# Answers' fetch, third layer norm and graph attention as one stage over the batch elements

### What does this kernel compute?

```python
def _layernorm(x, axis=-1, eps=1e-05):
    m = jnp.mean(x, axis=axis, keepdims=True)
    v = jnp.var(x, axis=axis, keepdims=True)
    return (x - m) / jnp.sqrt(v + eps)
...
def _L0_ffn_ref(x, Wr, br, W1, b1, W2, b2):      # 64 experts, top 2
    ...
    for e in range(E):
        h = jax.nn.relu(xf @ W1[e] + b1[e])
        y = h @ W2[e] + b2[e]
        out = out + combine[:, e:e + 1] * y
...
def _L1_attn_ref(inp, W, a):
    ALPHA = 0.01
    h = jnp.matmul(inp, W)
    ...
    f1 = jnp.einsum('bnf,f->bn', h, a1)
    f2 = jnp.einsum('bnf,f->bn', h, a2)
    e = f1[:, :, None] + f2[:, None, :]
    e = jnp.where(e > 0, e, ALPHA * e)
    attention = jax.nn.softmax(e, axis=-1)
    h_prime = jnp.matmul(attention, h)
    return jax.nn.elu(h_prime)
...
    h = _L0_tok_ref(x, ...)
    h = jnp.concatenate([h, txt], axis=1)
    h = h + _L0_attn_ref(_layernorm(h, axis=-1), ...)
    h = h + _L0_ffn_ref(_layernorm(h, axis=-1), ...)
    h = h + _L1_attn_ref(_layernorm(h, axis=-1), L1_attn_W, L1_attn_a)
    h = h + _L1_ffn_ref(_layernorm(h, axis=-1), ...)
```

### Which lines change?

The three blocks become one, `answers_attention`. The 72 fetches are the same and are issued at its start; each batch element has a semaphore of its own. VectorE weighs and adds, normalises and prepares batch element b + 1 between the `prob` tiles of batch element b: `combine` behind tile 0, `normalize` behind tile 1, `projected` behind tile 5, `row_max` behind tile 6, `heads` behind tile 7. TensorE takes the transposes, the projection, the `heads` rows and the two small steps of the largest `f2` behind its own tiles 2 to 6, and ScalarE the squares, the moves of the columns and the exponentials behind tiles 2 to 8. Of batch element 0 all this is done ahead of the first `prob` tile. The largest `f2` is found for one batch element at a time. The inverse root of the variance is made on VectorE with a shift, a subtraction from a constant and three Newton steps, in place of ScalarE's Sqrt, two reciprocals and a refinement. `hi` and `lo` have two copies in place of four. The weights of the experts are freed ahead of this block.

```diff
         run_experts(nc, c, c["moe"].table)
-        gather_answers(nc, c)
...
+        got = sb("got", [P, 2, N_TILES, D])
+        cen, sq = sb("ga_centered", [P, T_TILES, D]), sb("ga_squares", [P, T_TILES, D])
+        mean, var, rinv, part = (sb("ga_" + n, [P, T_TILES]) for n in ("mean", "var", "rinv", "part"))
+        part_i = sb("ga_part_i", [P, T_TILES], I32)
...
         top = sb("ga_top", [P, B])
-        hi = sb("ga_hi", [P, B, T])
-        lo = sb("ga_lo", [P, B, T])
+        hi = sb("ga_hi", [P, 2, T])
+        lo = sb("ga_lo", [P, 2, T])
...
+        PLAN = {2: ("cols0",), 3: ("cols1", "cols2"), 4: ("proj0", "proj1"), 5: ("heads", "most"), 6: ("top",)}
+        SUMS = {1: ("out0", "out1"), 2: ("out2",)}
+        order = ["wT", "rep"] + [f"{name}.0" for k in sorted(PLAN) for name in PLAN[k] if name != "heads"]
+        for b in range(B):
+            for k in range(T_TILES):
+                if b:
+                    order += [f"{name}.{b - 1}" for name in SUMS.get(k, ())]
+                if b + 1 < B:
+                    order += [f"{name}.{b + 1}" for name in PLAN.get(k, ()) if name != "heads"]
+        order += [f"out{q}.{B - 1}" for q in range(O_TURNS)]
+        turn = {name: n for n, name in enumerate(order)}
...
+        def place(name):
+            return ring[turn[name] % RING]
+
+        def emptied_of(name):
+            return emptied[turn[name] % RING]
+
+        def wait_filled(eng, name):
+            eng.wait_ge(filled, turn[name] + 1)
+
+        def wait_emptied(eng, name):
+            if turn[name] >= RING:
+                eng.wait_ge(emptied_of(name), turn[name] // RING)
+
+        def wait_read(eng, name):
+            eng.wait_ge(emptied_of(name), turn[name] // RING + 1)
...
+        def tiles(b):
+            return slice(b * T_TILES, (b + 1) * T_TILES)
...
+        @block.gpsimd
+        def _(pool):
+            pool.memset(got[:, :, T_TILES - 1::T_TILES, :], 0.0).then_inc(blank, 1)
+            pool.wait_ge(blank, 1)
+            for i in range(N_TILES):
+                n = last_rows(i % T_TILES)
+                for k in range(2):
+                    pool.indirect_dma_start(got[0:n, k, i, :], None, c["answers"],
+                                            bass.IndirectOffsetOnAxis(ap=slot[0:n, k, i:i + 1], axis=0))\
+                        .then_inc(fetched[i // T_TILES], 16)
...
+            pe.wait_ge(emptied_of("rep"), 1)
+
+            def columns(b, q):
+
+                pe.wait_ge(normed, b + 1)
+                wait_emptied(pe, f"cols{q}.{b}")
+                for j in range(OT):
+                    last = pe.transpose(place(f"cols{q}.{b}")[0:D, j * P:(j + 1) * P],
+                                        XN[:, b * T_TILES + q * OT + j, 0, :], ident[:, :])
+                last.then_inc(filled, 1)
+
+            def project(b, q):
+
+                first, past = H_TURNS[q]
+                wait_read(pe, f"cols{-(-past // OT) - 1}.{b}")
+                wait_emptied(pe, f"proj{q}.{b}")
+                for j in range(first, past):
+                    at = b * T_PAD + j * P
+                    last = pe.matmul(place(f"proj{q}.{b}")[:, (j - first) * WA:(j - first + 1) * WA],
+                                     XT[0:D, at:at + P], w[:, :], start=True, stop=True, skip_group_check=True)
+                last.then_inc(filled, 1)
...
+            def most_row(b):
+
+                pe.wait_ge(most_made, b + 1)
+                wait_emptied(pe, f"most.{b}")
+                pe.transpose(place(f"most.{b}")[0:1, 0:P], most[:, b:b + 1], ident[:, :]).then_inc(filled, 1)
+
+            def spread(b):
+
+                wait_read(pe, f"most.{b}")
+                wait_emptied(pe, f"top.{b}")
+                pe.matmul(place(f"top.{b}")[:, 0:1], ones_row[:, :], row_most[:, b:b + 1], start=True, stop=True)\
+                  .then_inc(filled, 1)
+
+            def prepare(b, k):
+
+                for name in PLAN.get(k, ()):
+                    if name[:4] == "cols":
+                        columns(b, int(name[4]))
+                    elif name[:4] == "proj":
+                        project(b, int(name[4]))
+                    elif name == "heads":
+                        heads(b)
+                    elif name == "most":
+                        most_row(b)
+                    else:
+                        spread(b)
...
-            heads(0)
-            pe.wait_ge(most_made, 1)
-            pe.wait_ge(read, 2 + H_TURNS)
-            pe.transpose(ps[0][0:B, 0:P], most[:, :], ident[:, :]).then_inc(most_turned, 1)
-            pe.wait_ge(diag_made, 1)
-            pe.matmul(ps[1][:, 0:B], ones[:, :], most_diag[:, :], start=True, stop=True).then_inc(most_spread, 1)
-            pe.wait_ge(topped, 1)
-
-            def finish(b):
...
+            for k in sorted(PLAN):
+                prepare(0, k)
             for b in range(B):
                 pe.wait_ge(heads_read, 2 * (b + 1))
                 for k in range(T_TILES):
@@ -1736,24 +1779,30 @@
                         last = pe.matmul(accs[b % 2][0:WA, q, 0:e - s], h[0:r, n, :], prob[0:r, n % 2, s:e],
                                          start=(k == 0), stop=(k == T_TILES - 1))
                     last.then_inc(used, 1)
-                    if b and k == 1:
...
-                    if b + 1 < B and k == 3:
-                        heads(b + 1)
-            finish(B - 1)
+                    if b:
+                        for name in SUMS.get(k, ()):
+                            finish(b - 1, int(name[3]))
+                    if b + 1 < B:
+                        prepare(b + 1, k)
+            for q in range(O_TURNS):
+                finish(B - 1, q)
 
         @block.scalar
         def _(act):
-            act.wait_ge(topped, 1)
...
+                act.wait_ge(heads_read, 2 * b + 1)
+                act.activation(lo[:, b % 2, :], lo[:, b % 2, :], ACT.Exp, scale=ALPHA - 1.0)
                 act.wait_ge(heads_read, 2 * (b + 1))
-                act.activation(hi[:, b, :], hi[:, b, :], ACT.Exp, scale=1.0 - ALPHA)
-                act.activation(lo[:, b, :], lo[:, b, :], ACT.Exp, scale=ALPHA - 1.0).then_inc(curves, 1)
+                act.activation(hi[:, b % 2, :], hi[:, b % 2, :], ACT.Exp, scale=1.0 - ALPHA)
+                act.activation(fac[:, 0, tiles(b)], f2[:, 0, tiles(b)], ACT.Exp, bias=tops[:, 0, b:b + 1])
+                act.activation(fac[:, 1, tiles(b)], f2[:, 1, tiles(b)], ACT.Exp, bias=tops[:, 1, b:b + 1])\
+                   .then_inc(curves, 1)
                 act.wait_ge(curves, b + 1)
 
+            square(0)
+            for q in range(O_TURNS):
+                move_columns(0, q)
             exps(0)
...
                         move_sums(b - 1)
-                    if b + 1 < B and k == 6:
-                        exps(b + 1)
                     if b and k == 5:
                         elu(b - 1)
+                    if b + 1 < B:
+                        if k == 2:
+                            square(b + 1)
+                        if k == 4:
+                            move_columns(b + 1, 0)
+                        if k == 5:
+                            move_columns(b + 1, 1)
+                            move_columns(b + 1, 2)
+                        if k == T_TILES - 1:
+                            exps(b + 1)
             move_sums(B - 1)
             elu(B - 1)
 
         @block.vector
         def _(dve):
             chain = Link(dve, c["dve_link"])
...
+            def combine(b):
+
+                here = rows[:, tiles(b), :]
+                dve.wait_ge(fetched[b], 16 * 2 * T_TILES)
+                for k in range(2):
+                    last = dve.tensor_tensor(got[:, k, tiles(b), :], got[:, k, tiles(b), :],
+                                             gate[:, k, tiles(b), None].to_broadcast([P, T_TILES, D]), ALU.mult)
+                chain(last)
+                for k in range(2):
+                    chain(dve.tensor_tensor(here, here, got[:, k, tiles(b), :], ALU.add))
+                chain(dve.tensor_reduce(mean[:, :], here, AX.X, ALU.add))
+                chain(dve.tensor_scalar(mean[:, :], mean[:, :], 1.0 / D, None, ALU.mult))
+                dve.tensor_tensor(cen[:, :, :], here, wide(mean), ALU.subtract).then_inc(centered, 1)
+
+            def normalize(b):
+
+                dve.wait_ge(squared, b + 1)
+                chain(dve.tensor_reduce(var[:, :], sq[:, :, :], AX.X, ALU.add))
+                chain(dve.tensor_scalar(var[:, :], var[:, :], 1.0 / D, EPS, ALU.mult, ALU.add))
+                chain(dve.tensor_scalar(part_i[:, :], var[:, :].bitcast(I32), 1, None, ALU.logical_shift_right))
+                chain(dve.tensor_scalar(rinv[:, :].bitcast(I32), part_i[:, :], -1.0, ROOT_GUESS, ALU.mult, ALU.add))
+                for _ in range(3):
+                    chain(dve.tensor_tensor(part[:, :], rinv[:, :], rinv[:, :], ALU.mult))
+                    chain(dve.scalar_tensor_tensor(part[:, :], part[:, :], -0.5, var[:, :], ALU.mult, ALU.mult))
```

(172 more changed lines are left out.)

51 lines of the change are left out of this document (12 added, 39 removed).

### Where does the old version spend its time?

The page is one execution under the profiler, slowest core; times in us unless marked ns, Lnnn a source line. Parts: engine busy times, 40 slices in busy tenths (PEclk is TensorE's granted clock), DMA queues, the critical chain, the costliest instruction groups (busy, mean ns, idle before and its releaser), DMA issues. The chain is left out here.

```text
span 4074.0 us, 180800 instructions
## 1 busy us (share of the span) xinstructions
PE 2867.1 (70%) x67049; PEld 2414.7 (59%) x67050; DVE 2585.6 (63%) x18704; ACT 2153.5 (53%) x16827; POOL 325.5 (8%) x668
## 2 busy tenths in 40 slices
PE   8599999999999999994455545455454545493376
PEld 3488888888888888884344444444444444483222
DVE  4677777777777777775565656565655656411377
ACT  1577777777777777773444444444444444110153
POOL 5000000000000000000000101010101010225200
PEclk9655555555555555555555555555555555555597
DMA  2494000000000000002000000000000000021000
GB/s 78 185 412 169 0 0 0 0 0 0 0 0 0 0 0 0 0 1 45 2 4 3 5 2 5 2 5 2 5 2 5 2 5 2 20 52 34 9 0 13
DMA packets 74883, 108.85 MB, mean 27 GB/s; under 512 B 54368, under 2 KB 60752, under 8 KB 65104
## 3 DMA queue, kind: packets, MB, share of 16 engines
q1 hardware_dynamic: 52017, 95.85, 6.6%
q10 hardware_dynamic: 17952, 4.46, 0.5%
q0 software_dynamic: 4608, 4.52, 0.5%
HBM read 19.10 MB, written 85.70 MB: 26 GB/s over the span
## 5 line engine op out<-in xcount | busy, mean ns | idle before, releaser
L559 PE MATMUL z_f_dec<-out_sub_dec,U 128*128 128x4 f16 x3303 | 265.9, 174 | 821.1 <-DVE out_sub_dec L615 819.4
L559 PEld LDWEIGHTS z_f_dec<-out_sub_dec,U 128*128 128x128 bf16 (+1 forms) x3303 | 174.4, 109 | 942.8 <-DVE out_sub_dec L615 942.8
L577 ACT ACTIVATE state_dec<-z_f_dec 128x4 f32<-128x4 f32 x1101 | 174.0, 158 | 695.4 <-PE z_f_dec L559 695.4
L559 PE MATMUL z_igo_bwd<-out_sub_bwd,U 128*128 128x4 f16 x9909 | 517.0, 166 | 3.2 <-issue 3.2
L559 PE MATMUL z_igo_fwd<-out_sub_fwd,U 128*128 128x4 f16 x9909 | 516.9, 166 | 0.0
L559 PE MATMUL z_igo_dec<-out_sub_dec,U 128*128 128x4 f16 x9909 | 511.1, 166 | 0.0
L597 DVE SCALAR_TENSOR_TENSOR cell_add_dec<-state_dec,c_half_dec 128x4 f32<-128x4 f32 x1101 | 180.7, 164 | 439.8 <-ACT state_dec L577 425.8
L559 PEld LDWEIGHTS z_igo_fwd<-out_sub_fwd,U 128*128 128x128 bf16 (+1 forms) x9909 | 448.4, 105 | 0.0
L559 PEld LDWEIGHTS z_igo_bwd<-out_sub_bwd,U 128*128 128x128 bf16 (+1 forms) x9909 | 444.4, 104 | 3.1 <-issue 3.1
L559 PEld LDWEIGHTS z_igo_dec<-out_sub_dec,U 128*128 128x128 bf16 (+1 forms) x9909 | 442.7, 105 | 0.0
L559 PE MATMUL z_igo_bwd<-out_rest_bwd,U 128*128 128x4 f16 x3303 | 330.0, 166 | 3.0 <-issue 3.0
(11 more groups left out here) (365 smaller groups left out, 9879.3 us busy)
## 6 DMA issues: line engine op xcount, KB each, us to landing
slots<-zeros SPq DMA_DIRECT2D x74, 1024.0 KB, 15.2
slot_rows<-slots SPq DMA_DIRECT2D x136, 32.0 KB, 1.7
answers<-res ACTq DMA_DIRECT2D x34, 128.0 KB, 2.0
gamma<-in_L_tok_d_gamma_batched SPq DMA_DIRECT2D x8, 512.0 KB, 7.7
expert_w<-in_L_ffn_W SPq DMA_DIRECT2D x1, 2048.0 KB
slots<-XN,slot POOLq DMA_INDIRECT x72, 2.2
got<-answers,answer_slot POOLq DMA_INDIRECT x72, 2.4
x_rows<-in_x SPq DMA_DIRECT2D x4, 256.0 KB, 7.2
```

The lines of the kernel that those rows point to most:

```text
L559: return pe.matmul(out, U[part][:, g * H:(g + 1) * H], h, start=False, stop=last, skip_group_check=True)
L577: act.activation(self.forget[:, :], self.z_of(k, 1), ACT.Tanh, scale=1.0 / Z_SCALE)\
```

### How fast was the old version?

| | us |
|---|---|
| median of 3 runs | 4075.38 (4072.19 to 4077.0) |
| profiled execution, time | 4075.72 |
| profiled execution, span | 4074.0 |
| busy in the span: TensorE matmul, VectorE, ScalarE, GpSimd | 2867.1, 2585.6, 2153.5, 325.5 |
| first indirect DMA of the answers' fetch starts at | 3711.3 |
| first operation of the fourth layer norm starts at | 3963.36 |

### What happened to the run time?

Run time went down by 1.7%.

| | before | after |
|---|---|---|
| median | 4075.23 us (4 runs, 4072.19 to 4077.0) | 4006.76 us (4 runs, 4005.95 to 4011.8) |
| ratio | | 0.9831, 95% interval 0.9819 to 0.9842 |
| profiled execution, time and span | 4075.72, 4074.0 | 4011.8, 4010.1 |
| first fetch issued at | 3711.26 | 3711.03 |
| first combine / weighing at | 3734.99 | 3734.82 |

The kernel is 68.5 us faster, 1.7%, and the interval of the ratio is clear of 1. Of this the two traces show 63.1 us between the first fetch and the fourth norm. The profiled execution of the changed kernel was the slowest of its four, 5 us above its median.

The account below looks back on a forecast made before the run. The prediction took VectorE to set the attention loop's pace, with in-order waits. First prob tile 97 us earlier, less 42 for three longer elements and 2 for a cold start, net 53 us, gave 4022 us, range 4000 to 4050.

Parts of the forecast that it names:

- Step 1: Ahead of the attention loop: element 0 prepared in an estimated 30 us, first prob tile near 3765, 97 us earlier.
- Step 2: Attention loop: 38 us for each of three elements with a successor, 42 more in sum, plus 2 for a cold start.
- Step 3: Attention loop: VectorE's about 30 us of work per batch element passes TensorE's 24, so VectorE sets the pace.
- Step 4: Attention loop: TensorE's clock stays at 0.50, tiles cost 3.9 us, elements over 50, about 4085 us; slower had chance 0.03.
- the way to the other side: Attention loop: idle TensorE stays at clock 0.50, eating all the 97 us saved, about 4085 us; slower had chance 0.03.
- Step 5: Element 0's preparation: Newton steps counted within 10 us for weighing, mean, squares, Newton steps and scaling; no gain of their own.

### Why was the prediction right, and what it had wrong?

**The main cause.** The change is worth 68.5 us because VectorE no longer waits for the answers of batch elements 1 to 3 before anything else can start. With that wait put back into the changed kernel, and nothing else undone, the program took 4072.3 us beside 4079.8 of the kernel before on that chip, a ratio of 0.9988 (0.9978 to 0.9997). With the same wait taken out of the kernel before, by fetching one quarter of the answers, it took 4013.6 us against 4076.2, and the changed kernel took 4008.5 us beside it. From both sides the fetch is about 60 us in the traces (with the wait taken out of the kernel before, the stretch from first fetch to fourth norm is 191.5 us in place of 252.1; with the wait put back into the changed kernel it is 249.9 in place of 189.0 and 186.8). All the rest of the pipeline together is worth 2 to 5 us of that stretch, and 5 to 8 us by the medians.

**The forecast.** It was 4022 us with 4000 to 4050, faster; measured were 4006.8. Direction and range held. The gain of 53 us was too small against 68.5: the first `prob` tile came 3.5 us earlier than forecast, the loop grew by 7 to 9 us less, and the remaining 3 to 5 us lie in no trace. The misses have the same sign, so none made up for another.

**Step 1, the earlier start: right.** The forecast had the first `prob` tile 97 us earlier, by a preparation of 30 us for one element. It came 100.5 us earlier, and the preparation took 27.1 us (9.7 up to the end of XN, the normalised rows, 17.4 from there to the first tile). In the kernel before VectorE stood idle three times between the first and the last quarter of the fetch. Two of these pauses are

```profile
3758.44 0.83 DVE L1600 TENSOR_TENSOR got<-got,gate 128x576 f32<-128x576 f32 x1 [20.31 <-DMA got<-answers,answer_slot]
3781.41 0.76 DVE L1600 TENSOR_TENSOR got<-got,gate 128x576 f32<-128x576 f32 x1 [19.77 <-DMA got<-answers,answer_slot]
```

and the third, ahead of the last quarter, is 20.33 us. So 60 of the 100.5 us are waits that are gone. The other 40 are weighing and adding, norm, projection and exponentials of three elements, which moved into the loop, and the gaps between the blocks. The forecast gave the 97 as one sum and didn't say how they split.

**Step 2, the loop carries the preparation: right in kind, over-sized by 7 to 9 us.** The forecast took 38 us for each element with a successor and 2 for a cold start, 44 us more than before. The two traces have periods of 33.8 to 37.0 us for these three, and the whole loop grew by 37.2 and 35.0 us (138.1 and 136.0 for 101.0). That is the term that was mis-sized. The growth eats nearly all of the 40 us of work that went away ahead of the loop, which is why little more than the fetch is left as a gain.

**Step 3, VectorE sets the pace: right in the main.** The forecast counted 30 us of VectorE work for an element; it was 27.7 in the second and third, before the change 16.6. With 4.5 us of it left out (weighing, adding, Newton steps) the periods fell from 35.9, 37.0 and 35.6 to 28.9, 29.5 and 29.1 us and the program to 3990.1 us, 19 us less by the ratios. Part of that is a kinder clock: beside an unchanged loop that ran at nearly the same clock, 0.90 against 0.89, the second period fell from 34.0 to 29.5 us, by just the work left out. But VectorE is idle for 8 to 11 us of a period as well. In the second period it waited in order for TensorE's projection (2.7 us), sums (2.1) and maximum (2.0) and for ScalarE (1.7). The loop is paced by VectorE's work and by these waits in its queue, neither alone.

**Step 4, the clock: the way to the other side came in part.** As the strongest way to the other side the forecast named a TensorE that stays at 0.50, with over 50 us for an element and 4085 us in all. Its own terms, three times some 27 us more and 11 in the last element, make about 92 us, less than the 97 saved, and so about 4070 us. The granted clock of the loop was 0.76 to 0.87, and the tiles around combine and normalize took 3.9 us in place of 2.0. But VectorE was busy with the next element in just that time, so the slow tiles were largely hidden. With useless matmuls in the pauses the clock was 0.95 to 0.99 in the first three periods, which were 33.8, 34.2 and 34.1 us, and the loop 131.0 us in all. With nothing but the wait for all fetches put ahead of it, the loop ran at 0.87 to 0.90 and took 131.5 us. So the clock costs 5 to 7 us of the 35 to 37 us that the loop lost, in the executions that were traced. "TensorE: Matmul & The Clock Gate" of the Trainium skill says, in its part "The HAM clock gate", that the number of matmuls that run cold differs between runs of one kernel. The two traces of the changed kernel agree: the third tile of element 0 took 3.93 us in one and 2.06 in the other.

**Step 5, the Newton steps: no gain.** The forecast only counted them into the preparation. With ScalarE's Sqrt put back the ratio to the kernel before was 0.9815 (0.9799 to 0.9832), against 0.9831 and 0.9832 with the Newton steps: not slower. The table load of 1.28 us ran while VectorE made the variance, VectorE waited 0.28 us, and it had six small operations less. The part "What ACT_TABLE_LOAD costs" of "ScalarE: Activation LUTs" in the Trainium skill gives 1283 ns for the load and 1380 more for a drain at each switch of tables. The trace agrees with the load and not with the drain: the load for Exp began 0.02 us behind the operation before it, and Exp started 0.02 us behind the end of its load.

**What stays open.** The traces account for 63 to 65 of the 68 us. The profiled executions of the changed kernel lay 5 and 3 us above their medians, and the faster ones have no trace. Tiles at the lower clock would be an explanation, as they make 5 to 7 us between traces of this loop, but it isn't shown. The 2 to 5 us of the rest of the pipeline are no larger than this variation.

### What carries over to other kernels?

Before a chain of stages is rebuilt into a pipeline, ask which single wait in it has nothing beside it: here a queue of indirect DMAs with idle engines was some 60 of 68 us, and the interleaving of weighing, norm and projection into VectorE's order gave 40 us ahead of the loop and took 35 to 37 in it. What is put between the tiles of a loop is free only on an engine that has slack there, and each wait that it brings along stops everything behind it. A table load on an engine that would be waiting anyway cost next to nothing here (0.28 us of VectorE's time), so replacing it by small operations on the busy engine didn't pay.

### What did the runs show of the hardware that was not expected?

The issue of an indirect DMA by GpSimd took longer beside some of VectorE's operations. With VectorE waiting for all fetches, the 72 issues took 940 to 1018 ns each, and 88.9 us from the first to the last. Beside the loop of the changed kernel single ones took up to 2041 ns, and the same way took 96.5 us. The views are the fetch of the changed kernel, of the one that waits for all fetches, of the kernel before, and of the one with less VectorE work (duration ns minimum/median/maximum, first and last start us):

```profile
L1689 POOL DMA_INDIRECT got<-answers,answer_slot x72: 940/947/2041, 3711.0 to 3807.5; - x72
L1689 POOL DMA_INDIRECT got<-answers,answer_slot x72: 940/944/1018, 3707.2 to 3796.1; - x72
L1589 POOL DMA_INDIRECT got<-answers,answer_slot x72: 940/944/1478, 3711.3 to 3802.4; - x72
L1689 POOL DMA_INDIRECT got<-answers,answer_slot x72: 940/947/2059, 3708.3 to 3808.7; - x72
```

In the kernel before, TensorE and ScalarE have nothing to do in this time, and all six issues of more than 1.1 us there lie beside VectorE's weighing and adding, as the one at 3735.10 us, which took 1.48 us beside the weighing at 3734.99. With weighing and adding left out of the loop, single issues still took up to 2059 ns, and all 14 of more than 1.1 us in that loop overlap a `prob` tile. So both kinds of operation go with it. Beside the Newton steps of element 0 the issues took 0.94 us, and beside `lo` and `hi`, which are as large as a `prob` tile, 0.95. What sets the one kind apart from the other was not tried.

It cost nothing, as element 3 is combined at 3836 us. In a kernel that needs its answers sooner it would.
